# Additions of neighbouring expert blocks ordered only where their expert differs

**Profile.** The page is one execution under the profiler, slowest core; times in us unless marked ns, Lnnn a source line. Parts: engine busy times, 40 slices in busy tenths (PEclk is TensorE's granted clock), DMA queues, the critical chain, the costliest instruction groups (busy, mean ns, idle before and its releaser), DMA issues. The chain is left out here.

```text
span 1209.0 us, 38463 instructions
## 1 busy us (share of the span) xinstructions
PE 1157.9 (96%) x12539; PEld 1040.0 (86%) x12540; DVE 1001.0 (83%) x2946; ACT 809.4 (67%) x1642; POOL 630.0 (52%) x736
## 2 busy tenths in 40 slices
PE   6999999999999999868999999999999999999996
PEld 4677777777777777658999999999999999999996
DVE  6789999999999999867978888888888888888883
ACT  5677777777777776656567666676676676666662
POOL 6346677677776765673643343443344434433443
PEclk9999999999999999868989999999999999999998
DMA  5122333333333334455687676676776766766753
GB/s 186 38 73 92 105 110 110 110 109 106 102 104 105 111 105 146 142 168 179 183 238 204 170 180 178 177 182 167 181 181 165 187 181 164 188 175 168 189 126 36
DMA packets 107673, 175.94 MB, mean 146 GB/s; under 512 B 14176, under 2 KB 82976, under 8 KB 107424
## 3 DMA queue, kind: packets, MB, share of 16 engines
q1 hardware_dynamic: 73472, 130.45, 34.0%
q0 software_dynamic: 26592, 36.46, 16.3%
q10 hardware_dynamic: 7488, 7.47, 1.9%
HBM read 126.21 MB, written 47.60 MB: 144 GB/s over the span
## 5 line engine op out<-in xcount | busy, mean ns | idle before, releaser
L1471 POOL DMA_INDIRECT out_rows<-y_gated,block_tokens x142 | 254.7, 1794 | 372.0 <-DMA out_rows<-y_gated,block_tokens 256.1
L583 PE MATMUL bank<-block_T_hi,w_hi 128*128 128x256 f32 x1136 | 327.8, 289 | 5.3 <-DVE block_T_lo L1205 5.3
L585 PE MATMUL bank<-block_T_hi,w_lo 128*128 128x256 f32 x1136 | 321.4, 283 | 0.0
L584 PE MATMUL bank<-block_T_lo,w_hi 128*128 128x256 f32 x1136 | 321.2, 283 | 0.0
L583 PEld LDWEIGHTS bank<-block_T_hi,w_hi 128*128 128x128 f32 x1136 | 218.2, 192 | 5.9 <-DVE block_T_lo L1205 5.9
L584 PEld LDWEIGHTS bank<-block_T_lo,w_hi 128*128 128x128 f32 x1136 | 218.2, 192 | 0.0
L585 PEld LDWEIGHTS bank<-block_T_hi,w_lo 128*128 128x128 f32 x1136 | 217.7, 192 | 0.0
L1215 DVE SCALAR_TENSOR_TENSOR act<-bank,block_b,silu_a 128x256 f32<-128x256 f32 x284 | 124.4, 479 | 79.8 <-PE bank L585 39.6
L832 ACT ACTIVATE act_hi<-act 128x512 fp32r<-128x512 f32 x142 | 89.8, 633 | 141.8 <-DVE act L1215 141.7
L702 ACT ACTIVATE probs_T<-bank 128x512 f32<-128x512 f32 x256 | 132.2, 602 | 66.2 <-PE bank L439 66.2
L1188 DVE TENSOR_TENSOR w_lo<-w_raw,w_hi 128x1024 fp32r<-128x1024 f32 x142 | 167.2, 1219 | 10.4 <-ACT w_hi L798 10.2
(11 more groups left out here) (176 smaller groups left out, 2511.9 us busy)
## 6 DMA issues: line engine op xcount, KB each, us to landing
w_raw<-in_L_ffn_W SPq DMA_DIRECT2D x142, 512.0 KB, 5.6
block_rows<-routed_rows SPq DMA_DIRECT2D x71, 272.0 KB, 5.0
x_in<-in_x SPq DMA_DIRECT2D x64, 128.0 KB, 2.4
ctx_T<-in_ctx SPq DMA_DIRECT2D x16, 512.0 KB, 4.2
x_res<-in_x SPq DMA_DIRECT2D x64, 128.0 KB, 2.7
out_rows<-x SPq DMA_DIRECT2D x64, 128.0 KB, 2.4
w_lo<-in_L_ffn_W ACTq DMA_DIRECT2D x8, 512.0 KB, 4.4
out_rows<-y_gated,block_tokens POOLq DMA_INDIRECT x142, 6.2
```

The lines of the kernel that those rows point to most:

```text
L583: mm(dst, w1h[k][:, c, at:at + P], xh[:, k, c, :], start=(c == 0), stop=False)
L584: mm(dst, w1h[k][:, c, at:at + P], xl[:, k, c, :], start=False, stop=False)
L585: last = mm(dst, w1l[k][:, c, at:at + P], xh[:, k, c, :], start=False, stop=(c == KC - 1))
L1471: nc.gpsimd.indirect_dma_start(out=out[:, :], out_offset=bass.IndirectOffsetOnAxis(ap=tk[:, u % U, t:t + 1], axis=0), in_=yg[:, u % 2, t, ...
```

**Starting point.**

| | before |
|---|---|
| median of 3 runs | 1208.92 us |
| the profiled execution, its own time | 1210.87 us |
| its span | 1209.0 us |
| PE busy | 1157.9 us (96%) |
| DVE busy | 1001.0 us (83%) |
| ACT busy | 809.4 us (67%) |
| POOL busy | 630.0 us (52%) |
| POOL, additions (L1471): 142 issues | busy 254.7 us, 1794 ns each |
| POOL, idle before them | 372.0 us, 256.1 us of it until earlier additions landed |
| an addition, issue to landing | 6.2 us (median) |

**Computes.**

```python
x = x + xattn(layernorm(x), ctx_1024, ...)
x = x + ffn(layernorm(x), W1, b1, W2, b2, Wr, br)

# ffn, for the rows xf of the layernorm
topk_val, topk_idx = top_k(xf @ Wr + br, 2)        # 2 of 8 experts
scores = softmax(topk_val)
a, g = split(xf @ W1[e] + b1[e], 2)                # W1: 8 x 256 x 1024
out_e = (silu(a) * g) @ W2[e] + b2[e]              # W2: 8 x 512 x 256
out = sum(out_e[topk_idx] * scores)
```

**Modification.** The block table gets a third row. It holds, for each block, 32 (the count that one block's two additions leave on a semaphore) where the block's expert differs from the expert of the block ahead, where it is the first of its table part, or where the block is idle, and 0 elsewhere. The additions are counted on two semaphores, one for even and one for odd blocks. GpSimd loads the entry of its block and waits for the other semaphore to reach the count before the previous block plus the entry: with 32 it waits for the previous block's additions, with 0 only for those of the block three back. The first three blocks always wait. The wait now stands ahead of the wait for the gated rows. VectorE's two waits and the last wait read the new semaphores. W1's loads in halves are in both kernels and stay as they are.

```diff
+    def upto2(i, u, per=16):
+        return i * (U // 2 * per) + (u // 2 + 1) * per
...
-        tab = sb("tables", [1, 2, NT], I32)
+        tab = sb("tables", [1, 3, NT], I32)
...
-        s_add = sem("rows_added"); s_turn = sem("add_turns")
+        s_add = [sem(f"rows_added{k}") for k in range(2)]; s_turn = sem("add_turns")
...
                 if has(i, u - U):
-                    dve.wait_ge(s_add, upto(i, u - U, 16 * ET))
+                    dve.wait_ge(s_add[u % 2], upto2(i, u - U, 16 * ET))
...
                 if has(i, u - 2):
-                    dve.wait_ge(s_add, upto(i, u - 2, 16 * ET))
+                    dve.wait_ge(s_add[u % 2], upto2(i, u - 2, 16 * ET))
...
                 step(V.tensor_scalar(tab[:, 0, at:at + n], ej, float(E - 1), None, ALU.min))
+                step(V.memset(st[:, 0:1], 1.0))
+                step(V.tensor_tensor(st[:, 1:n], ej[:, 1:n], ej[:, 0:n - 1], ALU.not_equal))
+                step(V.scalar_tensor_tensor(st, ej, float(E), st, ALU.is_ge, ALU.max))
+                step(V.tensor_scalar(tab[:, 2, at:at + n], st, float(16 * ET), None, ALU.mult))
...
+            def added_in_front(i, u):
+
+                k = blk(i, u)
+                landed = upto2(i, u - 1, 16 * ET)
+                if isinstance(i, int) and k < 3:
+                    pool.wait_ge(s_add[(u - 1) % 2], landed)
+                    return
+                if isinstance(i, int) and k in (3, M):
+                    pool.wait_ge(s_tab, 1 if k == 3 else 2)
+                other_expert = pool.value_load(tab[0:1, 2, bass.ds(k, 1)], min_val=0, max_val=16 * ET)
+                pool.wait_ge(s_add[(u - 1) % 2], other_expert + (landed - 16 * ET))
+
             def expert_slot(i, u):
+                if has(i, u - 1):
+                    added_in_front(i, u)
                 for t in range(ET):
                     pool.wait_ge(s_yg, upto(i, u, ET, t + 1))
-                    if t == 0 and has(i, u - 1):
-
-                        pool.wait_ge(s_add, upto(i, u - 1, 16 * ET))
                     pool.sem_inc(s_turn, 1)
                     nc.gpsimd.indirect_dma_start(out=out[:, :],
...
-                                                 in_=yg[:, u % 2, t, :], in_offset=None, compute_op=ALU.add).then_inc(s_add, 16)
+                                                 in_=yg[:, u % 2, t, :], in_offset=None, compute_op=ALU.add).then_inc(s_add[u % 2], 16)
...
-            pool.wait_ge(s_add, 16 * ET * NT)
+            for k in range(2):
+                pool.wait_ge(s_add[k], 16 * ET * ((NT + 1 - k) // 2))
```

More of the change, by code:

```diff
@@ L89, in upto @@
         return i * (U * per) + (u * per + (per if done is None else done))
-    def upto2(i, u):
-        return i * (U // 2 * 16) + (u // 2 + 1) * 16
+    def upto2(i, u, per=16):
+        return i * (U // 2 * per) + (u // 2 + 1) * per
     def turns(eng, slot, begun):
```

**Estimate beforehand.** The prediction took TensorE to bound the experts' blocks, with removed waits worth 0 us; 1208.9 us plus 0.9 and 0.2 us for table steps made 1210.0 us. It forecast 1209.8 us, range 1206.8 to 1211.8.

**Outcome.** The kernel now needs 0.55% more time.

The changed kernel takes 1216.90 us (median of 10 runs, 1215.56 to 1219.44), the kernel before, run beside it, 1209.86 us (10 runs). The ratio is 1.0055 with a 95% interval of 1.0042 to 1.0067, so +5.1 to +8.1 us. The profiled execution took 1217.88 us, its span is 1216.1 us, 7.1 us more than before.

The account below looks back on a forecast made before the run.

Parts of the forecast that it names:

- TensorE bounds the blocks; GpSimd's waits for earlier additions are off the path, worth 0 us.: Experts' blocks, 640 to 1195 us: TensorE is busy throughout, GpSimd's 372 us of idle time delays nobody; removing it gains 0 us.
- At the end the wait stays, since the last blocks are idle, worth 0 us.: Kernel's end: dropping the last additions' wait would give at most 3.2 us, but idle blocks keep it, so 0 us.
- The four late table steps add 0.9 us.: Late table build near 600 us: four added small VectorE steps go onto the path, about +0.9 us.
- the forecast for everything but the layout was +1.1 us: Both table builds: added VectorE steps cost +0.9 us in the late one and +0.2 us in the early one.
- Sum: 1210.0 us.: Whole kernel: 1208.9 us plus 0.9 and 0.2 us for the added table steps gives 1210.0 us.
- busy 554.35 of 555.00 us at clock 1.00: Experts' blocks, 640 to 1195 us: TensorE's busy time at full granted clock, taken as showing that it bounds the kernel.
- The other side named: Neighbouring blocks' additions run free at the end, or land earlier and speed TensorE: about 1206 us; faster by over 0.2%: 0.11.
- the 10%: Whole kernel: the chance of 0.10 given to a result slower by over 0.2%.

**Why the prediction was wrong.**

The forecast was 1209.8 us, no change; measured were 1216.90 us against 1209.86 us for the kernel before, 0.55% slower. The main cause is one that the sum had no term for: the third row made the block table's tile longer, every tile allocated behind it moved by 288 bytes, and with it the start of W1's high and low parts of the even blocks, from 32 bytes past a multiple of 64 to a multiple of 64. TensorE's matmuls on them then started 120 ns apart instead of 116.8. With 48 matmuls in the up product of each of 36 even blocks that makes an estimate of 48 x 36 x 3.2 ns = 5.5 us; from TensorE's first matmul of block 10 to that of block 70 (counted from 0) the traces show 5.0 us (544.50 against 539.50). The kernel before with nothing but that unused third row took 1216.24 us, a ratio of 1.0045 (+3.9 to +7.1 us), with 544.49 us from block 10 to block 70. The whole change with the row in a tile behind all others took 1212.47 us, a ratio of 1.0021 (+1.3 to +3.8 us), with 539.89 us there.

Step by step:

- **"TensorE bounds the blocks; GpSimd's waits for earlier additions are off the path, worth 0 us."** It held in the main. The waits for additions fell from 237.0 to 46.5 us with no gain, and the changed kernel with every wait put back took 1217.41 us, ratio 1.0058 (1.0039 to 1.0078), no different from the changed kernel's 1.0055. That is 0 to within some 2.4 us, and the margin was not wide: with TensorE a little faster, in the run that moved the odd blocks' tiles by 32 bytes, the old order once held VectorE for 4.54 us and TensorE for 2.92 us.
- **"At the end the wait stays, since the last blocks are idle, worth 0 us."** It held: the last pair was still issued only after a wait of 3.09 us for the pair before it. That the last blocks are idle is argued from the count of rows; no trace shows it.
- **"The four late table steps add 0.9 us."** They took 0.82 us (1.03 us from one old table step to the next, against 0.21), and the first matmuls of blocks 5 and 6 lay 0.83 us further apart. That size was right, but the forecast for everything but the layout was +1.1 us, where the run with the change and the old layout measured 2.5 us (+1.3 to +3.8). The rest, some 1.5 us, isn't accounted for. About 1 us of it may be the earlier additions: from the first matmul of block 6 to that of block 15 that run took 84.72 us against 83.78 us before, in one execution each.
- **"Sum: 1210.0 us."** Here the prediction failed (its last line shades the sum to 1209.8 and gives no reason). It took "busy 554.35 of 555.00 us at clock 1.00" as a fixed amount of work, to which the change adds only its own steps. TensorE's busy share can't show its pace: both kernels show 100.00 busy in 100 us, with 848 matmuls in one and 840 in the other. Two signs could be had beforehand: the diff changes the shape of a tile that others are allocated behind, and in the trace of the kernel before the matmuls of even and odd blocks already ran at different paces, 116.8 and 119.6 ns.
- **The other side named was "faster" (1206 us).** No way to a slower kernel was on the list: the 10% for it had no mechanism behind them, and the range ended 5 us too low.

That the slower pace comes with where the tiles lie and not with the order of the additions is shown by the two runs that part them: the larger table alone gives it with the old additions (119.9 ns in the even blocks' up products), and the new additions without the larger table leave it at 116.9 ns. By the Trainium skill, page "SBUF — State Buffer", section "SBUF: two separate sides", engine ports and DMA ports are apart, so that a DMA and a compute instruction do not slow each other there. This case agrees, as TensorE's pace stayed at 119.9 to 120.0 ns whether GpSimd's additions, which are DMAs, waited for each other or not. By the Trainium skill, page "TensorE: Matmul & The Clock Gate", section "Back-to-back issue gap", the spacing in a stream of weight loads and matmuls is set by both. The traces agree in that either operand's place altered it: moving the even blocks' W1 tiles (with the other tiles behind the table, and no instruction changed) by 3.1 ns, and moving the tiles of the moving operands by 96 bytes by 1.8 ns. The isolated form that this section of the Trainium skill gives, 256 / 2.4 + 2.5, would make an estimate of 109.2 ns, where 116.8 to 120.0 ns were measured, and the measurement decides.

**What to carry to other kernels.**

Before pricing a change, ask what else it moves: a tile that grows by a few hundred bytes shifts all that is allocated after it, and with it the operands of a TensorE that is busy all the time. Put new small tiles behind the old ones, or pad them, so that an experiment changes one thing, and run the allocation alone when a kernel comes out slower with no wait to show for it. Where TensorE reads "100% busy", compare instructions per 100 us, or start to start, before calling its work unchanged.

**What the runs showed of the hardware.**

The pace of fp32r matmuls of 128x128 by 256 columns, at granted clock 1.00, changed with where the operands start in a partition. The operands are slices of 512 or 1024 bytes of their tiles, so the start of a tile modulo 256 is that of every operand in it. Each pace is a mean from one profiled execution.

| stationary starts, modulo 256 | moving starts | start to start | seen in |
|---|---|---|---|
| 128 | 128 | 119.9 to 120.0 ns | all blocks of the changed kernel |
| 96 | 128 | 116.8 to 116.9 ns | even blocks' up product, before, and in the two runs that moved the odd blocks' tiles |
| 160 | 128 | 118.2 to 118.4 ns | the odd blocks' tiles moved by 32 bytes |
| 224 | 128 | 118.2 to 118.8 ns | the odd blocks' tiles moved by 96 bytes |
| 96 | 224 | 118.6 ns | the moving operands moved by 96 bytes |
| 128 | 224 | 119.8 to 119.9 ns | the same run, odd blocks and down products |

Of those tried, the best aligned starts were the slowest. Which part of the chip makes the difference, by what rule 96 and 224 differ, and whether it is the start modulo 256 that counts, stays open; other starts weren't tried. The 32-byte move made the whole kernel faster, 1206.25 us, a ratio of 0.9967 (0.9950 to 0.9984) to the kernel before, with 32 and 224 bytes of unused memory a partition as its only difference.
